# Spreading dx from three bf16 parts: one product over 96 stacked rows, or three products over 32 rows each

## Chip, cores and metric

One Trainium2 chip; the kernel runs on all 8 of its cores, each with a batch of 4 images of the 32, and no core talks to another. The metric is the device time of the slowest core in microseconds (us), as the median of several runs.

## What is computed

The reference is one layer of an image model. For each image: a token reduction (4x4 pixels to one token by attention over the 16 pixels), then a pair of state-space scans (one forward, one backward, each with its own weights) beside a depthwise convolution, then 16 gated experts. The part around the change is the scan:

```python
dt = softplus(proj[..., :DI_] + dt_b)
dA = exp(dtt[..., None] * A)
h = h * dA + dtt[..., None] * Bt[:, :, None, :] * xt[..., None]
y = einsum('bhpn,bhn->bhp', h, Ct)
```

with 8 heads, 16 channels p in a head, 16 states n. The recurrence over the 256 tokens runs for every (head, state) pair and every p.

## The kernel before

Each engine has its own program, and semaphores order them. The order of the work is written out by hand: the tables `PE_AT`, `ACT_AT`, `DVE_AT` and `POOL_AT` (lines 50 to 73) say after which pair of p a side step is issued.

The first stage (lines 208 to 696) is the token attention, one step per two images. Then comes the "tower": four rounds r (forward for the two image pairs, then backward). In a round, 16 recurrences (one for each p) of 128 partitions (16 states x 8 heads) by 512 columns (2 images x 256 tokens) are done in 8 pairs. For one pair:

- SyncE's queue lands dt for two p, copied to all 16 states, from `dt_rows` in HBM (`land_dt`, line 1458, 512 KB). There are 8 landing slots, so the landing of pair i waits until the decay of pair i-4 has read its slot.
- ScalarE makes two decays exp(dt*A) of it (`decay`, line 1091).
- TensorE spreads dx = dt*xi, which has one row for each (p, head), to 128 partitions in PSUM (`spread_dx`, lines 829 and 833), into one of two sets of two banks.
- VectorE multiplies by B in PSUM (`inject`, line 1259) and runs the recurrence (`scan`, line 1267). A scan frees the two banks for the pair after the next.
- GpSimd multiplies the states by C (`times_c`, line 1195), and TensorE sums them over the states (`sum_states`, line 852).

dx is held exactly as three bf16 parts (high, middle, low): ScalarE rounds the high and middle part (lines 1074, 1078), GpSimd subtracts (lines 999, 1003; VectorE in round 0). The products that spread it come in two kinds. For p 0 to 3 three products over 128 rows accumulate, one for each part, by `psel`. For p 4 to 15, one product over 96 rows, by `rsel`, reads `t.rows`, in which SyncE's queue has stacked the three parts as 3 x 32 rows (`stack_dx`, line 1467, three copies of 128 KB in each round). SyncE issues them after landings 0 and 1 of a round and ahead of landing 2, and each waits for its part; the queue is in order, so landing 2 waits with them.

Beside the pairs, each round carries a chain that makes the input of the next: `gated` on VectorE (line 1275) waits for the last sum of states; `project_out` on TensorE (863); a square on ScalarE (1018), issued behind the decays of pair 3; `variance` on TensorE (796); a logarithm and an exponential on ScalarE (1024, 1026); `scale` on VectorE (1249); `project_in` of xi and z on TensorE (806), issued behind the spread of pair 3 and `skip` (845); Silu on ScalarE (1034, 1042); the decays of pair 4; softplus (1051 to 1059); and on GpSimd dt and dx (988, 995). In round 3 the chain ends in `add_backward` (1293), `centre` (790), square, `variance` and `scale`.

After round 3 comes the expert stage, two passes of 16 experts.

Of the kernel before, what the change touches and what calls it, by code (L numbers as in the profile page):

```python
# [20 lines left out]
BF16 = mybir.dt.bfloat16  # L21
# [13 lines left out]
SP = DI // HEADS  # L35
# [63 lines left out]
class Core:  # L99


    def __init__(self, nc):
        self.nc = nc
        self.sems = {}
        self.weights_in = nc.alloc_semaphore("weights_in")
        self.out_written = nc.alloc_semaphore("out_written")
        self.pack = nc.alloc_sbuf_tensor("pack", [128, PACKED], F32)
        self.bsel = nc.alloc_sbuf_tensor("bsel", [128, 4 * 128], F16)
        self.rsel = nc.alloc_sbuf_tensor("rsel", [96, 4 * 128], BF16)
        self.psel = nc.alloc_sbuf_tensor("psel", [128, 4 * 128], BF16)  # L110
        self.wq = nc.alloc_sbuf_tensor("wq_folded", [128, 128], F32)
        self.wk = nc.alloc_sbuf_tensor("wk_folded", [128, 128], F32)
        self.wv = nc.alloc_sbuf_tensor("wv_folded", [128, 128], F32)
        self.cols = nc.alloc_sbuf_tensor("cols", [128, 16], F32)
        self.neg_a = nc.alloc_sbuf_tensor("neg_a", [128, 2 * SP], F32)
        self.h = nc.alloc_sbuf_tensor("h", [128, COLS], F32)
        self.x = nc.alloc_sbuf_tensor("x_norm", [128, COLS], F32)
        self.wo_centred = nc.alloc_sbuf_tensor("wo_centred", [128, C], F32)
        self.w_raw = nc.alloc_sbuf_tensor("w_raw", [128, 2 * EXPERTS * HID], F32)
        self.ident = nc.alloc_sbuf_tensor("ident", [128, 128], F32)  # L120
        self.w3 = nc.alloc_sbuf_tensor("w3", [128, EXPERTS * C], F32)
# [34 lines left out]

def attention_and_tower(core, xin, params, bsel, rsel, psel, weights, out):

# [49 lines left out]
    with nc.Block() as block:  # L208
        @block.sync
        def _(sp):  # L210
            def load_pixels(s):
                for c in range(KCH):
                    sp.dma_start(xt[s][:, chunk(c)], xin[s][:, chunk(c)]).then_inc(S(f"x_in{s}_{c}"), 16)

            load_pixels(0)
            sp.dma_start(core.pack[:, 0:EARLY], params[:, 0:EARLY]).then_inc(S("params_in"), 16)
            load_pixels(1)
            sp.dma_start(core.pack[:, EARLY:], params[:, EARLY:]).then_inc(S("late_params_in"), 16)
            sp.dma_start(core.bsel[:, :], bsel).then_inc(S("late_params_in"), 16)
            sp.dma_start(core.rsel[:, :], rsel).then_inc(S("late_params_in"), 16)  # L220
            sp.dma_start(core.psel[:, :], psel).then_inc(S("late_params_in"), 16)
            for kept, source in zip((core.w_raw, core.ident, core.w3), weights):
                sp.dma_start(kept[:, :], source).then_inc(core.weights_in, 16)
            tower_sync(sp, core, t, tower_sem, out)
# [40 lines left out]
        def _(act):  # L265
# [85 lines left out]
            base(0)  # L351
            act.wait_ge(S("late_params_in"), 64)
            act.activation(core.neg_a[:, 0:SP], p("f_alog"), ACT.Exp)
# [5 lines left out]
        def _(dve):  # L359
# [35 lines left out]
            def fold_late():  # L395

                dve.wait_ge(S("late_params_in"), 64)
                for i, d in enumerate("fb"):
# [142 lines left out]
        def _(pe):  # L541
# [23 lines left out]
            def fold_late():  # L565
                pe.wait_ge(S("late_params_in"), 64)
                pe.wait_ge(S("q_scaled"), STEPS)
# [131 lines left out]
class Tower:  # L699
# [4 lines left out]
    def __init__(self, core):  # L704
# [5 lines left out]
        self.soft, self.dt, self.dx, self.rest = (take(WIDE) for _ in range(4))  # L710
        self.parts = [take(WIDE // 2, BF16) for _ in range(3)]
        self.rows = [take(4 * WIDE // 2, BF16)]
        self.landing = take(LANDINGS * WIDE)
        self.decay = take(DECAYS * WIDE)

        for pair in (self.xi, self.zs, self.bm, self.cm):
            pair.append(take(WIDE))
        self.rows.append(take(4 * WIDE // 2, BF16))
        self.conv = take(COLS)
# [59 lines left out]
def tower_tensor(pe, core, t, S):  # L779
# [36 lines left out]
    def spread_dx(r, i):  # L816

        for k in (2 * i, 2 * i + 1):
            n = SP * r + k
            j, m = divmod(k, 4)  # L820
            if k == 0:
                pe.wait_ge(S("dx_part"), 3 * (r + 1))
            if k == 4:
                pe.wait_ge(S("dx_rows"), 48 * (r + 1))
            if n >= 4:
                pe.wait_ge(S("scan"), n - 3)
            if k < 4:
                for part in range(3):
                    mm = pe.matmul(wide(t.dx_bank, n, 1), core.psel[:, 128 * k:128 * k + 128], t.parts[part],  # L829
                                   start=(part == 0), stop=(part == 2))  # L830
                mm.then_inc(S("dx_mm"), 1)
                continue
            pe.matmul(wide(t.dx_bank, n, 1), core.rsel[:, 128 * j:128 * j + 128],  # L833
                      t.rows[r % 2][0:96, m * WIDE:(m + 1) * WIDE], start=True, stop=True).then_inc(S("dx_mm"), 1)

# [147 lines left out]
def tower_chain(engine, t, S):  # L983
# [13 lines left out]
    def part_rest(r):  # L997
        engine.wait_ge(S("dx_part"), 3 * r + 1)
        engine.tensor_tensor(t.rest, t.dx, t.parts[0], ALU.subtract).then_inc(S("dx_rest"), 1)

    def part_low(r):
        engine.wait_ge(S("dx_part"), 3 * r + 2)
        engine.tensor_tensor(t.parts[2], t.rest, t.parts[1], ALU.subtract).then_inc(S("dx_part"), 1)  # L1003

# [3 lines left out]
def tower_scalar(act, core, t, S):  # L1008
# [60 lines left out]
    def part_high(r):  # L1069
        act.wait_ge(S("dx"), r + 1)  # L1070
        if r >= 1:
            act.wait_ge(S("dx_rows"), 48 * r)
            act.wait_ge(S("dx_mm"), SP * (r - 1) + 4)
        act.activation(t.parts[0], t.dx, ACT.Copy).then_inc(S("dx_part"), 1)

    def part_middle(r):
        act.wait_ge(S("dx_rest"), r + 1)
        act.activation(t.parts[1], t.rest, ACT.Copy).then_inc(S("dx_part"), 1)

# [362 lines left out]
def tower_sync(sp, core, t, S, out):  # L1442
# [17 lines left out]

    def stack_dx(r):

        if r >= 2:
            sp.wait_ge(S("dx_mm"), SP * (r - 1))
        for i in range(3):
            sp.wait_ge(S("dx_part"), 3 * r + i + 1)
            sp.dma_start(t.rows[r % 2][32 * i:32 * i + 32, :].rearrange("r (m c) -> r m c", m=4), t.parts[i])\
              .then_inc(S("dx_rows"), 16)

    for r in range(4):  # L1470
        save_dt(r)
        land_dt(r, 0)
        land_dt(r, 1)
        stack_dx(r)
        for i in range(2, PAIRS):
            land_dt(r, i)
# [34 lines left out]

def program(nc, xin, params, bsel, rsel, psel, ident, wmoe, w3, out):
    core = Core(nc)
    with core.stage():
        attention_and_tower(core, xin, params, bsel, rsel, psel, (wmoe, ident, w3), out)

# [101 lines left out]
```

## Time and profile before

| | us |
|---|---|
| median of 3 runs | 307.24 (305.3 to 308.26) |
| the profiled execution, its own time | 304.65 |
| its span, slowest core (core 2) | 302.7 |
| spans of the 8 cores | 294.6 to 302.7 |

The profile is of one execution of the slowest core. Its span runs from the first to the last instruction; the own time of that execution is 1.95 us longer. A row of the timeline that merges several instructions (x2, x6) runs from the first start to the last end. The trace shows an fp32 product as two instructions.

### The profile page before, as it was taken

The page shows a single profiled execution, that of the slowest core. Times are in us where ns is not written, and L with a number is a line of the kernel's source. Part 1 is how long each engine was busy: PE and PEld are TensorE (multiplying, and loading weights), DVE is VectorE, ACT ScalarE, POOL GpSimd, SP SyncE. Part 2 cuts the span into 40 slices and gives each one's busy share as a digit, 9 for nine tenths or more (in the row PEclk, how much of TensorE's full clock was granted, in tenths as well). Part 3 has the DMA queues.
Part 4 walks back from the last instruction along what each step waited for, and adds up shares of the span by engine and source line. Part 5 has one row for each costly group of instructions (what it writes and reads, how often), then busy time and mean ns, then how long its engine had stood idle before and what let it go on. Part 6 is the DMA issues. An engine that isn't in the chain of part 4 may idle for free.

```text
span 302.7 us, 2631 instructions; the slowest of 8 cores (294.6 to 302.7 us)
## 1 busy us (share of the span) xinstructions
PE 208.8 (69%) x804; PEld 73.6 (24%) x804; DVE 216.9 (72%) x231; ACT 146.5 (48%) x218; POOL 160.7 (53%) x100
## 2 busy tenths in 40 slices
PE   0099998893277647566947778385916399999993
PEld 0072242421123312112411142011301023233331
DVE  0637457978886696998999799887699935844542
ACT  1521675323639249794694448635450029333330
POOL 0019006004130053997459933998956456888882
PEclk9999999999579955968795859768555569999999
DMA  6999200000000798599408890499500265639720
GB/s 123 336 289 344 92 0 0 1 0 0 1 2 35 161 210 187 144 184 250 114 35 186 211 211 2 122 163 241 116 0 4 71 207 141 141 111 238 179 48 17
DMA packets 12145, 37.22 MB, mean 123 GB/s; under 512 B 1348, under 2 KB 3684, under 8 KB 11876
## 3 DMA queue, kind: packets, MB, share of 16 engines
q1 hardware_dynamic: 12132, 37.06, 49.4%
q8 instruction: 6, 0.10, 0.1%
q14 instruction: 7, 0.06, 0.1%
HBM read 34.11 MB, written 1.38 MB: 117 GB/s over the span
## 4 chain that ended last, share of the span: by engine, by line
PE 34%; DVE 25%; DMA 15%; ACT 10%; issue 7%; POOL 5%; SPq 1%; POOLq 0%; DVEq 0%; ACTq 0%
DMA arena<-dt_rows 11%; DVE arena L1267 5%; PE psum L903 5%; PE psum L894 5%; PE psum L599 5%; PE psum L895 4%; DMA arena<-in_xin 4%; POOL arena L1195 3%; DVE psum L1259 3%; DVE arena L458 3%; ACT arena L1091 3%; PE psum L806 2%; DVE arena L419 2%; PE psum L547 2%; PE psum L845 2%
## 5 line engine op out<-in xcount | busy, mean ns | idle before, releaser
L1195 POOL TENSOR_TENSOR arena<-arena 128x1024 f32<-128x1024 f32 (+1 forms) x36 | 75.7, 2114 | 44.0 <-DVE arena L1267 42.6
L1267 DVE TENSOR_TENSOR_SCAN arena<-arena,psum 128x1024 f32<-128x1024 f32 (+1 forms) x36 | 73.4, 2047 | 8.2 <-ACT arena L1091 4.0
L1091 ACT ACTIVATE arena<-arena,neg_a 128x510 f32<-128x510 f32 x64 | 41.8, 709 | 29.6 <-DMA arena<-dt_rows 27.9
L1214 POOL TENSOR_TENSOR arena<-arena 128x512 f32<-128x512 f32 x32 | 40.6, 1271 | 13.2 <-ACT arena L1122 13.2
L1259 DVE TENSOR_TENSOR psum<-psum,arena 128x1024 f32<-128x1024 f32 x32 | 38.9, 1216 | 3.8 <-PE psum L829 2.9
L1122 ACT ACTIVATE arena<-psum 128x512 f32<-128x512 f32 x32 | 19.0, 597 | 37.9 <-PE psum L895 37.8
L1376 DVE TENSOR_TENSOR arena<-psum,arena 128x512 f32<-128x512 f32 x32 | 21.9, 690 | 20.3 <-POOL arena L1214 19.1
L833 PE MATMUL psum<-arena,rsel 96*128 96x512 bf16 x48 | 20.2, 513 | 20.3 <-DVE arena L1267 15.6
L852 PE MATMUL psum<-arena,pack 128*32 128x512 f32 x128 | 25.1, 868 | 13.1 <-POOL arena L1195 13.1
L894 PE MATMUL psum<-arena 128*128 128x512 f16 x64 | 25.5, 398 | 4.7 <-DVE arena L1267 4.7
L895 PE MATMUL psum<-arena 128*128 128x512 f16 x64 | 25.3, 395 | 0.0
L903 PE MATMUL psum<-arena,w 128*64 128x256 f32 x128 | 20.5, 404 | 1.6 <-DVE arena L1376 1.6
L829 PE MATMUL psum<-arena,psel 128*128 128x512 bf16 x48 | 15.6, 479 | 5.9 <-POOL arena L1003 3.3
L250 POOL TENSOR_TENSOR arena<-arena 128x1024 f32<-128x1024 f32 x2 | 4.7, 2356 | 27.4 <-ACT arena L328 27.4
L599 PE MATMUL psum<-arena,wk_folded 128*128 128x512 f32 x32 | 15.5, 622 | 3.1 <-DVE arena L433 3.1
L814 PE MATMUL psum<-arena,pack 128*128 128x512 f32 x24 | 14.1, 688 | 4.3 <-ACT arena L1034 3.4
L599 PE MATMUL psum<-arena,wv_folded 128*128 128x512 f32 x32 | 15.1, 604 | 1.2 <-ACT arena L307 0.7
L234 POOL TENSOR_TENSOR arena<-arena 128x2048 f32<-128x2048 f32 x1 | 4.5, 4522 | 21.1 <-DMA arena<-in_xin 21.1
L307 ACT ACTIVATE arena<-psum 128x1024 f32<-128x1024 f32 x8 | 8.2, 1023 | 13.9 <-PE psum L599 13.9
L833 PEld LDWEIGHTS psum<-arena,rsel 96*128 96x128 bf16 x48 | 3.9, 110 | 37.9 <-DVE arena L1267 23.7
L806 PE MATMUL psum<-x_norm,pack 128*128 128x256 f32 x32 | 10.9, 497 | 3.2 <-DVE x_norm L1249 3.2
L555 PE MATMUL psum<-arena,pack 128*128 128x128 f32 x6 | 1.6, 448 | 15.9 <-DVE arena L380 15.9
(168 smaller groups left out, 329.8 us busy)
## 6 DMA issues: line engine op xcount, KB each, us to landing
arena<-dt_rows SPq DMA_DIRECT2D x32, 512.0 KB, 7.8
arena<-d_rows SPq DMA_DIRECT2D x14, 512.0 KB, 5.4
arena<-in_xin SPq DMA_DIRECT2D x8, 512.0 KB, 11.1
w_raw<-in_wmoe SPq DMA_DIRECT2D x1, 2048.0 KB, 21.8
arena<-arena SPq DMA_DIRECT2D x12, 128.0 KB, 7.3
pack<-in_params SPq DMA_DIRECT2D x1, 1178.0 KB, 17.1
dt_rows<-arena SPq DMA_DIRECT2D x4, 256.0 KB, 2.0
arena<-d_rows SPq DMA_DIRECT2D x4, 256.0 KB, 4.8
```

The costliest lines, as they stand in the source:

```text
L599: mm = pe.matmul(dst[:, b * BANK:(b + 1) * BANK], weights, source[:, b * BANK:(b + 1) * BANK], start=True, stop=True)
L833: pe.matmul(wide(t.dx_bank, n, 1), core.rsel[:, 128 * j:128 * j + 128], t.rows[r % 2][0:96, m * WIDE:(m + 1) * WIDE], start=True, stop=Tru ...
L852: mm = pe.matmul(t.y_bank[r % 2][32 * m:32 * m + 32, :], p("ysel", 32 * j, 32), wide(t.state, 4 * quad + m, 1), start=False, stop=(j == 3))
L894: pe.matmul(bank[n % len(bank)], t.w_high[:, at:at + HID], t.tokens[j], start=True, stop=False)
L895: pe.matmul(bank[n % len(bank)], t.w_low[:, at:at + HID], t.tokens[j], start=False, stop=True).then_inc(S(name), 1)
L903: mm = pe.matmul(t.y_bank[j][64 * q:64 * q + 64, 0:T], core.w3[:, 64 * e:64 * e + 64], t.hidden[n % HIDDENS][:, q * T:(q + 1) * T], start= ...
L1091: act.activation(by_seq(wide(t.decay, n, 1))[:, :, 1:T], by_seq(wide(t.landing, n, 1))[:, :, 1:T], ACT.Exp, scale=core.neg_a[:, at:at + 1] ...
L1195: pool.tensor_tensor(part, part, t.cm[r % 2].unsqueeze(1).to_broadcast([128, w, WIDE]), ALU.mult).then_inc(S("ch"), w)
L1214: pool.tensor_tensor(part, part, wide(t.landing, n, 1), ALU.mult).then_inc(S("act_d"), 1)
L1259: dve.tensor_tensor(pair, pair, t.bm[r % 2].unsqueeze(1).to_broadcast([128, 2, WIDE]), ALU.mult).then_inc(S("inject"), 2)
L1267: dve.tensor_tensor_scan(wide(t.state, n, w), wide(t.decay, n, w), wide(t.dx_bank, n, w), 0.0, ALU.mult, ALU.add)\
L1376: dve.tensor_tensor(t.hidden[n % HIDDENS], t.h2_bank[n % 4], t.act_h[n % ACTS], ALU.mult).then_inc(S("hidden"), 1)
```

## The change

Every p is now spread by three accumulating products over 32 rows: the 32 rows of the parts that hold its group j of four p, against the same 32 rows of `psel`. `t.rows`, `rsel` and the copies that filled them are gone. As products read the parts nearly to the end of a round, the parts have two sets of buffers, used in turn.

```diff
@@ Tower.__init__
-        self.parts = [take(WIDE // 2, BF16) for _ in range(3)]
-        self.rows = [take(4 * WIDE // 2, BF16)]
+        self.parts = [[take(WIDE // 2, BF16) for _ in range(3)] for _ in range(2)]
@@ spread_dx
             if k == 0:
                 pe.wait_ge(S("dx_part"), 3 * (r + 1))
-            if k == 4:
-                pe.wait_ge(S("dx_rows"), 48 * (r + 1))
             if n >= 4:
                 pe.wait_ge(S("scan"), n - 3)
-            if k < 4:
-                for part in range(3):
-                    mm = pe.matmul(wide(t.dx_bank, n, 1), core.psel[:, 128 * k:128 * k + 128], t.parts[part],
-                                   start=(part == 0), stop=(part == 2))
-                mm.then_inc(S("dx_mm"), 1)
-                continue
-            pe.matmul(wide(t.dx_bank, n, 1), core.rsel[:, 128 * j:128 * j + 128],
-                      t.rows[r % 2][0:96, m * WIDE:(m + 1) * WIDE], start=True, stop=True).then_inc(S("dx_mm"), 1)
+            group = slice(32 * j, 32 * j + 32)
+            for part in range(3):
+                mm = pe.matmul(wide(t.dx_bank, n, 1), core.psel[group, 128 * m:128 * m + 128], t.parts[r % 2][part][group, :],
+                               start=(part == 0), stop=(part == 2))
+            mm.then_inc(S("dx_mm"), 1)
@@ part_high
-        if r >= 1:
-            act.wait_ge(S("dx_rows"), 48 * r)
-            act.wait_ge(S("dx_mm"), SP * (r - 1) + 4)
+        if r >= 2:
+            act.wait_ge(S("dx_mm"), SP * (r - 1))
@@ tower_sync
-    def stack_dx(r):
-
-        if r >= 2:
-            sp.wait_ge(S("dx_mm"), SP * (r - 1))
-        for i in range(3):
-            sp.wait_ge(S("dx_part"), 3 * r + i + 1)
-            sp.dma_start(t.rows[r % 2][32 * i:32 * i + 32, :].rearrange("r (m c) -> r m c", m=4), t.parts[i])\
-              .then_inc(S("dx_rows"), 16)
-
     for r in range(4):
         save_dt(r)
-        land_dt(r, 0)
-        land_dt(r, 1)
-        stack_dx(r)
-        for i in range(2, PAIRS):
+        for i in range(PAIRS):
             land_dt(r, i)
@@ kernel
-    rsel = np.concatenate([r96[:, None] % 32 == 8 * j + i[None] % 8 for j in range(4)], 1)
-    psel = np.concatenate([r128[:, None] == 4 * (i[None] % 8) + m for m in range(4)], 1)
+    psel = np.concatenate([r128[:, None] % 32 == 4 * (i[None] % 8) + m for m in range(4)], 1)
```

The load of `rsel` (96 KB) goes too, and the three waits for the late parameters count 48 instead of 64.

SyncE's queue, round 0 and the start of round 1, before (1447 saves dt, 1458 lands it, 1467 stacks a part):

```order
L1447 DMA dt_rows<-arena 128x512 [waits tower_dt]
L1458 DMA arena<-dt_rows 128x1x1024 [waits tower_dt_saved]
L1458 DMA arena<-dt_rows 128x1x1024
L1467 DMA arena<-arena 32x4x512 [waits tower_dx_part] x3
L1458 DMA arena<-dt_rows 128x1x1024 x2
L1458 DMA arena<-dt_rows 128x1x1024 [waits tower_decay] x4
L1447 DMA dt_rows<-arena 128x512 [waits tower_dt]
```

The same place now (1437 saves, 1448 lands):

```order
L1437 DMA dt_rows<-arena 128x512 [waits tower_dt]
L1448 DMA arena<-dt_rows 128x1x1024 [waits tower_dt_saved]
L1448 DMA arena<-dt_rows 128x1x1024 x3
L1448 DMA arena<-dt_rows 128x1x1024 [waits tower_decay] x4
L1437 DMA dt_rows<-arena 128x512 [waits tower_dt]
```

The first four landings now follow each other with nothing between.

TensorE in round 1, from the spread of pair 2 to the input projections of the next round, before (833 spreads, 863 is `project_out`, 796 `variance`, 845 `skip`, 806 `project_in`):

```order
L833 MATMUL psum<-arena,rsel 128x512 [waits tower_scan,tower_dx_rows]
L833 MATMUL psum<-arena,rsel 128x512 [waits tower_scan]
L863 MATMUL psum<-arena,wo_centred 64x256 [waits tower_c_out,tower_gated]
L863 MATMUL psum<-arena,wo_centred 64x256
L796 MATMUL psum<-arena,pack 128x256 [waits tower_b_out,tower_squares]
L833 MATMUL psum<-arena,rsel 128x512 [waits tower_scan] x2
L845 MATMUL psum<-arena,pack 128x512 [waits tower_z]
L806 MATMUL psum<-x_norm,pack 128x256 [waits tower_x_ready]
```

The same place now (823 spreads, 854 is `project_out`, 792 `variance`, 836 `skip`, 802 `project_in`):

```order
L823 MATMUL psum<-arena,psel 128x512 [waits tower_scan]
L823 MATMUL psum<-arena,psel 128x512 x2
L823 MATMUL psum<-arena,psel 128x512 [waits tower_scan]
L823 MATMUL psum<-arena,psel 128x512 x2
L854 MATMUL psum<-arena,wo_centred 64x256 [waits tower_c_out,tower_gated]
...
L792 MATMUL psum<-arena,pack 128x256 [waits tower_b_out,tower_squares]
L823 MATMUL psum<-arena,psel 128x512 [waits tower_scan]
L823 MATMUL psum<-arena,psel 128x512 x2
L823 MATMUL psum<-arena,psel 128x512 [waits tower_scan]
L823 MATMUL psum<-arena,psel 128x512 x2
L836 MATMUL psum<-arena,pack 128x512 [waits tower_z]
L802 MATMUL psum<-x_norm,pack 128x256 [waits tower_x_ready]
```

Where two products stood ahead of `project_out`, and two ahead of `skip`, there are six.

## Rows read from the trace of the kernel before

**Rows 1.** Busy time by engine in 103 to 241.9 us; columns PE, PEld, DVE, ACT, POOL, clock, DMA:
```profile
103.00:241.90 138.90, 87.38 (x281) 26.05 (x278) 120.42 (x96) 77.53 (x120) 97.71 (x52) 0.69 0.62 138
```
**Rows 2.** Timeline of SyncE's queue, round 0: start us, us, line:
```profile
97.84 1.28 SPq L1458 DMA_DIRECT2D arena<-dt_rows  x2
99.17 2.00 SPq L1467 DMA_DIRECT2D arena<-arena  x3
101.21 17.57 SPq L1458 DMA_DIRECT2D arena<-dt_rows  x6
```
**Rows 3.** Timeline of ScalarE, round 0: start us, us, line [idle before, releaser]:
```profile
103.97 1.33 ACT L1091 ACTIVATE arena<-arena,neg_a 128x510 f32<-128x510 f32 x2 [4.71 <-DMA arena<-dt_rows]
106.41 1.33 ACT L1091 ACTIVATE arena<-arena,neg_a 128x510 f32<-128x510 f32 x2 [1.12 <-DMA arena<-dt_rows]
111.10 1.33 ACT L1091 ACTIVATE arena<-arena,neg_a 128x510 f32<-128x510 f32 x2 [3.36 <-DMA arena<-dt_rows]
...
116.91 1.33 ACT L1091 ACTIVATE arena<-arena,neg_a 128x510 f32<-128x510 f32 x2
```
**Rows 4.** Timeline of VectorE, scan of pair 3 of round 0:
```profile
118.32 2.29 DVE L1267 TENSOR_TENSOR_SCAN arena<-arena,psum 128x1024 f32<-128x1024 f32 x1 [2.39 <-ACT arena L1091]
```
**Rows 5.** Timeline of TensorE, six products of pairs 0 and 1 of round 1:
```profile
131.39 2.72 PE L829 MATMUL psum<-arena,psel 128*128 128x512 bf16 x6 [2.60 <-DVE arena L1267]
...
135.26 1.47 PE L829 MATMUL psum<-arena,psel 128*128 128x512 bf16 x6
```
**Rows 6.** Timeline of TensorE, round 1, the rows of the order above:
```profile
138.56 0.59 PE L833 MATMUL psum<-arena,rsel 96*128 96x512 bf16 x2 [0.25 <-DVE arena L1267]
139.13 0.65 PE L863 MATMUL psum<-arena,wo_centred 128*64 128x256 f32 x4
141.87 1.22 PE L796 MATMUL psum<-arena,pack 128*128 128x256 f32 x2 [2.09 <-ACT arena L1018]
142.89 1.06 PE L833 MATMUL psum<-arena,rsel 96*128 96x512 bf16 x2
143.74 1.92 PE L845 MATMUL psum<-arena,pack 128*128 128x512 f32 x2
145.45 3.25 PE L806 MATMUL psum<-x_norm,pack 128*128 128x256 f32 x8
```
**Rows 7.** Timeline of ScalarE, the same place:
```profile
140.13 1.33 ACT L1091 ACTIVATE arena<-arena,neg_a 128x510 f32<-128x510 f32 x2 [0.89 <-DMA arena<-dt_rows]
141.36 0.45 ACT L1018 ACTIVATE arena<-psum,cols 128x256 f32<-128x256 f32 x1
```
**Rows 8.** TensorE's busy time and granted clock (third column from the right) by stretches:
```profile
134.50:141.20 6.70, 4.51 (x28) 0.99 (x20) 6.37 (x6) 3.60 (x6) 5.34 (x5) 1.00 0.88 225
141.80:148.00 6.20, 6.13 (x12) 3.80 (x13) 4.63 (x4) 2.70 (x5) 2.68 (x2) 0.50 0.94 217
```
**Rows 9.** Timeline of TensorE, the same kinds of products at the full clock:
```profile
99.77 1.99 PE L806 MATMUL psum<-x_norm,pack 128*128 128x256 f32 x8 [1.77 <-DVE x_norm L1249]
...
150.06 1.12 PE L814 MATMUL psum<-arena,pack 128*128 128x512 f32 x2
```
**Rows 10.** Timeline of VectorE, the gate and scale of rounds 2 and 3:
```profile
172.19 0.69 DVE L1275 TENSOR_TENSOR arena<-psum,arena 128x512 f32<-128x512 f32 x1 [1.61 <-PE psum L852]
...
176.78 0.48 DVE L1249 SCALAR_TENSOR_TENSOR x_norm<-psum,cols,arena 128x256 f32<-128x256 f32 x1 [0.35 <-ACT arena L1026]
...
216.54 0.42 DVE L1249 SCALAR_TENSOR_TENSOR x_norm<-psum,arena 128x256 f32<-128x256 f32 x1 [2.24 <-ACT arena L1026]
```
**Rows 11.** Timeline of TensorE, last pair of round 1 and round 3 ahead of centre:
```profile
161.31 1.03 PE L833 MATMUL psum<-arena,rsel 96*128 96x512 bf16 x2
...
210.35 1.03 PE L833 MATMUL psum<-arena,rsel 96*128 96x512 bf16 x2 [2.91 <-DVE arena L1267]
```
**Rows 12.** Span and mean granted clock by core:
```profile
core 3: 302.5 us, clock 0.812
...
core 6: 294.6 us, clock 0.870
```

More of the change, by code:

```diff
@@ L108, in __init__ @@
         self.bsel = nc.alloc_sbuf_tensor("bsel", [128, 4 * 128], F16)
-        self.rsel = nc.alloc_sbuf_tensor("rsel", [96, 4 * 128], BF16)
         self.psel = nc.alloc_sbuf_tensor("psel", [128, 4 * 128], BF16)
@@ L154, in bank, with attention_and_tower @@
         return self.psum[:, b * BANK:(b + n) * BANK]
-def attention_and_tower(core, xin, params, bsel, rsel, psel, weights, out):
+def attention_and_tower(core, xin, params, bsel, psel, weights, out):
     nc, p, S = core.nc, core.p, core.sem
@@ L219, in _ @@
             sp.dma_start(core.bsel[:, :], bsel).then_inc(S("late_params_in"), 16)
-            sp.dma_start(core.rsel[:, :], rsel).then_inc(S("late_params_in"), 16)
             sp.dma_start(core.psel[:, :], psel).then_inc(S("late_params_in"), 16)
@@ L351, in _ @@
             base(0)
-            act.wait_ge(S("late_params_in"), 64)
+            act.wait_ge(S("late_params_in"), 48)
             act.activation(core.neg_a[:, 0:SP], p("f_alog"), ACT.Exp)
@@ L395, in fold_late @@
             def fold_late():
-                dve.wait_ge(S("late_params_in"), 64)
+                dve.wait_ge(S("late_params_in"), 48)
                 for i, d in enumerate("fb"):
@@ L565, in fold_late @@
             def fold_late():
-                pe.wait_ge(S("late_params_in"), 64)
+                pe.wait_ge(S("late_params_in"), 48)
                 pe.wait_ge(S("q_scaled"), STEPS)
@@ L717, in __init__ @@
             pair.append(take(WIDE))
-        self.rows.append(take(4 * WIDE // 2, BF16))
         self.conv = take(COLS)
@@ L998, in part_rest @@
         engine.wait_ge(S("dx_part"), 3 * r + 1)
-        engine.tensor_tensor(t.rest, t.dx, t.parts[0], ALU.subtract).then_inc(S("dx_rest"), 1)
+        engine.tensor_tensor(t.rest, t.dx, t.parts[r % 2][0], ALU.subtract).then_inc(S("dx_rest"), 1)
     def part_low(r):
         engine.wait_ge(S("dx_part"), 3 * r + 2)
-        engine.tensor_tensor(t.parts[2], t.rest, t.parts[1], ALU.subtract).then_inc(S("dx_part"), 1)
+        engine.tensor_tensor(t.parts[r % 2][2], t.rest, t.parts[r % 2][1], ALU.subtract).then_inc(S("dx_part"), 1)
     return add_dt, times_xi, part_rest, part_low
@@ L1070, in part_high @@
         act.wait_ge(S("dx"), r + 1)
-        if r >= 1:
-            act.wait_ge(S("dx_rows"), 48 * r)
-            act.wait_ge(S("dx_mm"), SP * (r - 1) + 4)
-        act.activation(t.parts[0], t.dx, ACT.Copy).then_inc(S("dx_part"), 1)
+        if r >= 2:
+            act.wait_ge(S("dx_mm"), SP * (r - 1))
+        act.activation(t.parts[r % 2][0], t.dx, ACT.Copy).then_inc(S("dx_part"), 1)
     def part_middle(r):
         act.wait_ge(S("dx_rest"), r + 1)
-        act.activation(t.parts[1], t.rest, ACT.Copy).then_inc(S("dx_part"), 1)
+        act.activation(t.parts[r % 2][1], t.rest, ACT.Copy).then_inc(S("dx_part"), 1)
     def decay(r, i):
@@ L1509, in tower_sync, with program @@
     sp.wait_ge(core.out_written, 32)
-def program(nc, xin, params, bsel, rsel, psel, ident, wmoe, w3, out):
+def program(nc, xin, params, bsel, psel, ident, wmoe, w3, out):
     core = Core(nc)
     with core.stage():
-        attention_and_tower(core, xin, params, bsel, rsel, psel, (wmoe, ident, w3), out)
+        attention_and_tower(core, xin, params, bsel, psel, (wmoe, ident, w3), out)
 def kernel(**inputs):
@@ L1549 @@
     bsel = np.concatenate([(i[:, None] // 32 == g) & (i[:, None] % 16 == i[None] // 8) for g in range(4)], 1)
-    r96 = np.arange(96)
-    rsel = np.concatenate([r96[:, None] % 32 == 8 * j + i[None] % 8 for j in range(4)], 1)
     r128 = np.arange(128)
-    psel = np.concatenate([r128[:, None] == 4 * (i[None] % 8) + m for m in range(4)], 1)
+    psel = np.concatenate([r128[:, None] % 32 == 4 * (i[None] % 8) + m for m in range(4)], 1)
     def ph(w):
@@ L1603 @@
     arrays = {"xin": x[0], "params": params,
-              "bsel": bsel.astype(np.float16), "rsel": rsel.astype(mybir.dt.np(BF16)), "psel": psel.astype(mybir.dt.np(BF16)),
+              "bsel": bsel.astype(np.float16), "psel": psel.astype(mybir.dt.np(BF16)),
               "ident": np.eye(128).astype(f32),
```

## The prediction, made before the changed kernel was run

> **What bounds the kernel now.** I read the windows first, then each engine's timeline. The change touches only the tower's scan stage, 103 to 241.9 us of the slowest core. There VectorE is busy 120.4 of 138.9 us, TensorE 87.4, ScalarE 77.5, GpSimd 97.7 [rows 1]. So VectorE sets the pace, and what can be won or lost is in its 18.5 us of idle time and in what could make it wait more. Three kinds of idle time matter here.
>
> First, landings. ScalarE waits for landed dt before its decays in round 0: 4.71, 1.12 and 3.36 us [rows 3]. SyncE's queue shows why the third wait is long: two landings at 97.84, then the three stack copies at 99.17, and only at 101.21 the third landing [rows 2]. The late decays of pair 2 push the table load, three Silus, second table load and decays of pair 3, and VectorE idles 2.39 us before the scan of pair 3 [rows 4].
>
> Second, the side chain from `gated` to `scale`. In round 1 `project_out` ends at 139.78 (139.13 + 0.65), but the square that reads it starts at 141.36, because it stands behind the decays of pair 3, which waited for their landing [rows 6, 7]. In rounds 2 and 3 VectorE idles 1.61 us ahead of a gate, 0.35 and 2.24 us ahead of a scale [rows 10].
>
> Third, TensorE. It isn't the bound by its busy time, but it works in order, and side steps stand behind spreads. Its clock is at times 2.4 GHz (1.00 in the rows) and at times 1.2 GHz (0.50): between 134.5 and 141.2 it was granted 1.00 while busy 4.51 of 6.7 us; then it idled 2.09 us before line 796, and in 141.8 to 148.0 it was granted 0.50 though busy 6.13 of 6.2 us [rows 6, 8]. Six three-part products of a pair took 2.72 us at the one and 1.47 at the other [rows 5].
>
> **The change part by part.** Terms are in us, plus for time won.
>
> *A. Stack copies leave the queue, round 0: +2.2.* Landing 2 is issued right behind landing 1, about 2.0 us earlier (101.21 against 99.17), and 3 x 128 KB no longer run ahead of it. Landings 0 and 1 released their decays 2.44 us apart (103.97, 106.41), so the third would come at about 108.9 in place of 111.10 [rows 3]. Everything on ScalarE up to the decays of pair 3 moves by that 2.2, and VectorE has 2.39 of idle time to give [rows 4]. What is late next is VectorE itself. Softplus for round 1 follows on the same engine and moves as well, so the gain reaches the next round. Ends: 1.7 (if the landings share bandwidth more than I think) and 2.6.
>
> *B. Round 1, `gated` to `scale`: +0.6.* The landing of pair 2 no longer waits for the last part, so ScalarE has no reason to be in the decays of pair 3 at 139.8; the square gains 141.36 - 139.78 = 1.6 [rows 6, 7]. Against it, the spread of pair 2 ahead of `project_out` has six products in place of two. At the full clock that is 1.47 against 0.59 [rows 5, 6], 0.9 more; the rest is 0.7, and I take 0.6. At half clock it would be 2.72 in place of 0.59 and `project_out` slower: -0.5 at the low end.
>
> *C. Round 1, spread of pair 3 ahead of `skip` and `project_in`: 0, between -1.7 and +1.6.* Two products took 1.06, `skip` 1.92, the projections 3.25, all at half clock [rows 6]. If the clock is still half, six products cost 2.72 - 1.06 = 1.7 more, and this shifts Silu, decays of pair 4 and softplus, for which GpSimd's dt and so the next gate wait. If the added products keep the engine at the full clock, the spread costs 1.47 - 1.06 = 0.4 more, but `skip` takes about 1.12 (two fp32 instructions over 512 columns, line 814) and the projections 1.99 [rows 9]: 0.8 and 1.3 won, net +1.6 to +1.7. The added 0.9 us of work falls into just the stretch in which the engine went idle before the clock fell; but it doesn't fill the gap of 2.09. The trace can't tell which, so I take the middle.
>
> *D. Round 2: +0.1 for `gated` to `scale` (VectorE idles only 0.35 there [rows 10], so no more can be given back), and 0 for its pair 3, with the ends of C.* At half clock `gated` to `scale` loses 0.9, of which VectorE's idle time takes in 0.4: -0.5.
>
> *E. Round 3, spread of pair 3 ahead of `centre`: -1.0, between -1.7 and +1.1.* TensorE idles 2.91 us before that spread [rows 11], and the added work ahead fills only 0.9 of it, so half clock is likelier than in C. The chain spread, `skip`, `centre`, square, `variance`, root, `scale` is one on which VectorE already idles 2.24 us [rows 10], so the 1.7 goes straight to the end. At the full clock the same shortening of `skip`, `centre` and `variance` (0.8, and some 0.7 for the two) outweighs the 0.4.
>
> *F. The other spreads: 0.* 96 products are added in all (12 p x 2 more x 4 rounds), at 2.72/6 or 1.47/6 each 23 to 44 us of TensorE work [rows 5]. The cover is VectorE's own pair: a scan frees the banks, and the next inject on them is due one inject and one scan later, 1.22 + 2.29 = 3.5 us; six products at 2.72 fit, if nothing else stands ahead of them in the queue. Pairs 0 and 1 of each round have shown this since before: they are already made of six products. If a sum of states (late from GpSimd) stands ahead, as at the last pair of rounds 1 and 2, up to 1.7 is lost at that pair, but the gate behind it waits 1.61 for GpSimd anyway [rows 10], which takes it in. Low end: -1.5 in sum.
>
> *G. Parts in two sets, one load of 96 KB less: 0.* No part row waits for a buffer in the trace, and the new wait of the high part (products of two rounds ago) has long been met when it is issued. The `rsel` load is hidden under the token stage.
>
> Sum: 2.2 + 0.6 + 0 + 0.1 - 1.0 = 1.9 won. The profiled execution took 304.65 of its own time, span 302.7 and 1.95 around it; so 302.75 of its own. It lies 2.6 below the median of the runs shown, 307.24, and the same 1.9 gives 305.3.
>
> One price no row here shows: no product of this kernel reads only 32 rows. The nearest row is the six over 128 rows, and I price by it; 96 rows (1.06 for two at half clock) cost per product about the same as 128. The Trainium skill (TensorEngine Tiling (Array Packing), Key Properties) says that changing between tilings drains TensorE, and here the spread changes it before and after each pair. [...]
>
> **The rivals.**
>
> *R1, the full clock: about 300.0.* The 23 us and more of added work keep TensorE from the gaps in which its clock fell. For it: the two stretches of rows 8, and the cores: core 3 at mean clock 0.812 spans 302.5, core 6 at 0.870 only 294.6 [rows 12]. Against it: gaps that come from waits for GpSimd and from the chain itself stay, and the slowest of 8 cores counts. Worked out: A 2.2, B 0.6, C 1.6, D 1.7, E 1.1, together 7.2, so 307.24 - 7.2 = 300.0. The Trainium skill says the same in general (TensorE: Matmul & The Clock Gate, Why this matters for your kernels): gaps between bursts of matmuls return the clock to its low level. By that rule alone the time would be R1's; that the gap in front of line 796 was followed by the half clock agrees with it.
>
> *R2, TensorE's queue in the side chain: about 311.1, slower.* The mechanism is the six products ahead of each side step at half clock. It decides once the clock is 0.50 whenever the spread of pair 3 starts, in all three rounds. Worked out: A 2.2, B -0.5, C -1.7, D -0.5 and -1.7, E -1.7, together -3.9: 307.24 + 3.9 = 311.1. For it: the clock was 0.50 at pair 3 of round 1 [rows 8], and by their durations (1.03) also at pair 3 of round 3 [rows 11]. Against: the same work raises the clock sooner once it runs.
>
> *R3, the landings gain nothing: about 307.5.* The change does shorten the queue, but landing 2 isn't due to the queue but to the bandwidth of 4 x 512 KB at once. Then A is 0.4 or so and the rest cancels. For it: the DMA engines were about fully busy in that stretch, judged by the landings 2.4 us apart. Against: the stack's 384 KB were part of that.
>
> **How the numbers follow.** My forecast, with mixed clock, 303 to 307.5: 0.39. R1, below 303: 0.31. R2, above 309: 0.18. R3, 307 to 309: 0.12. About 1%, 3.1 us, is what a measurement of this kernel can tell from no change. Faster by more than that is below 304.2: R1 and a quarter of my own, 0.41. Slower, above 310.3: R2 almost whole, 0.17. Same: 0.42. The range reaches from just below R1 to R2: 299 to 311.5, with about 2 in 10 outside of it. Because cases of both signs matter, the likeliest one's own range is 303 to 307.5.
>
> **What would show each step.** A: the decays of pair 2 of round 0 some 5 us after the first, not 7.1, and no idle time above 0.5 before the scan of pair 3. B: the square of round 1 right behind `project_out`. C, D, E: six products in 1.3 to 1.5 us with `skip` near 1.1 (full clock), or 2.6 to 2.7 with `skip` near 1.9 (half) at pair 3 of rounds 1 to 3; and the mean clock of 103 to 240, 0.69 before. F: idle time of VectorE put down to line 823 before injects. Wrong would be: products over 32 rows that start more than 0.45 us apart at half clock or 0.25 at full; a clock above 0.85 over the whole stage (R1); or injects that wait for the spread in most pairs.

## The result, and the profile after

The changed kernel takes 321.25 us (median of 4 runs), the kernel before on the same chip 307.11: the ratio is 1.046, with a 95% interval of 1.040 to 1.052. That is 14 us slower where 1.9 us faster was forecast, and outside of the range given. In some executions the cores of one die show a lower clock than the others and take longer: the ratios leave these out, and the profile of the kernel before is of such an execution (median span 302.4 us on one die, 297.6 on the other), so a difference to that profile comes out somewhat too small.

The profiled execution of the changed kernel has a span of 318.0 us on its slowest core, 15.3 more than before. Nearly all of it is in the scan stage: from the first inject to the end of the last scan it lasts from 104.08 to 257.8 us, 153.7, where it was 103.19 to 241.9, 138.7.

Windows of the changed kernel's slowest core (columns as in [rows 1]; the granted clock is the third from the right): three long stretches around the starts of rounds 1, 2 and 3, one between the first two, and the whole stage.

```profile
137.60:156.80 19.20, 18.62 (x51) 6.19 (x50) 14.27 (x11) 4.79 (x8) 10.21 (x6) 0.52 0.43 96
156.90:163.50 6.60, 6.60 (x27) 2.04 (x26) 5.62 (x4) 6.37 (x10) 0.79 (x2) 1.00 0.00 0
169.70:191.50 21.80, 21.23 (x58) 5.59 (x55) 14.74 (x12) 9.04 (x14) 14.47 (x8) 0.50 0.83 188
207.30:240.00 32.70, 30.53 (x84) 8.45 (x80) 22.42 (x27) 13.97 (x22) 27.16 (x14) 0.50 0.54 124
103.00:257.80 154.80, 130.77 (x381) 37.34 (x379) 120.88 (x96) 78.07 (x120) 97.96 (x52) 0.61 0.50 117
```

Against [rows 1] one column stands out. VectorE, ScalarE and GpSimd are busy for as long as before (120.9, 78.1, 98.0 us), TensorE for 130.8 in place of 87.4, and its clock is 0.61 in place of 0.69. TensorE works almost without a gap in the three long stretches, and is still granted 0.50 to 0.52, that is 1.2 GHz nearly all of the time. In the last of them it is busy 30.5 of 32.7 us and never leaves it. Products over 32 rows also ran at the full clock, though: in 156.9 to 163.5 it was granted 1.00.

TensorE's timeline of the changed kernel at the place of [rows 6], and around the last pair of round 1:

```profile
144.02 2.73 PE L823 MATMUL psum<-arena,psel 32*128 32x512 bf16 x6
146.69 1.12 PE L854 MATMUL psum<-arena,wo_centred 128*64 128x256 f32 x4
148.39 1.22 PE L792 MATMUL psum<-arena,pack 128*128 128x256 f32 x2 [0.57 <-ACT arena L1009]
149.54 2.73 PE L823 MATMUL psum<-arena,psel 32*128 32x512 bf16 x6
152.20 2.08 PE L836 MATMUL psum<-arena,pack 128*128 128x512 f32 x2
154.07 2.85 PE L802 MATMUL psum<-x_norm,pack 128*128 128x256 f32 x8
156.85 1.46 PE L823 MATMUL psum<-arena,psel 32*128 32x512 bf16 x6
...
163.61 1.46 PE L823 MATMUL psum<-arena,psel 32*128 32x512 bf16 x6
167.91 1.94 PE L843 MATMUL psum<-arena,pack 128*32 128x512 f32 x8 [2.84 <-POOL arena L1185]
169.78 5.42 PE L823 MATMUL psum<-arena,psel 32*128 32x512 bf16 x12
```

Six products over 32 rows take what six over 128 rows took [rows 5]: 2.73 at half clock, 1.46 at the full. The price of one product was right. What was wrong is which of the two levels it runs at. The last rows show how the clock was lost in round 1: six products in 1.46 us at the full clock, then 2.84 us in which TensorE waited for GpSimd ahead of a sum of states (843), then half clock.

VectorE's groups of the changed kernel in 103 to 257.8 us (last column: idle time before them and who ended it), and below them its wait before the scale of round 3 and one of its injects, the last of round 1:

```profile
L1257 DVE TENSOR_TENSOR_SCAN arena<-arena,psum 128x1024 f32<-128x1024 f32 (+1 forms) x36 | 73.4, 2047 | 7.7 <-ACT arena L1081 3.7 <-DVE psum L1249 1.6 <-PE psum L843 0.2
L1249 DVE TENSOR_TENSOR psum<-psum,arena 128x1024 f32<-128x1024 f32 x32 | 39.0, 1218 | 11.3 <-PE psum L823 11.3
...
L1265 DVE TENSOR_TENSOR arena<-psum,arena 128x512 f32<-128x512 f32 x3 | 2.1, 692 | 5.7 <-PE psum L843 5.7
L1239 DVE SCALAR_TENSOR_TENSOR x_norm<-psum,cols,arena 128x256 f32<-128x256 f32 x2 | 1.0, 484 | 4.2 <-ACT arena L1017 4.2
```

```profile
172.62 1.23 DVE L1249 TENSOR_TENSOR psum<-psum,arena 128x1024 f32<-128x1024 f32 x1 [2.57 <-PE psum L823]
...
231.67 0.42 DVE L1239 SCALAR_TENSOR_TENSOR x_norm<-psum,arena 128x256 f32<-128x256 f32 x1 [4.24 <-ACT arena L1017]
```

The same groups of the kernel before, in 103 to 241.9 us:

```profile
L1267 DVE TENSOR_TENSOR_SCAN arena<-arena,psum 128x1024 f32<-128x1024 f32 (+1 forms) x36 | 73.4, 2047 | 8.2 <-ACT arena L1091 4.0 <-DVE psum L1259 2.0
L1259 DVE TENSOR_TENSOR psum<-psum,arena 128x1024 f32<-128x1024 f32 x32 | 38.9, 1216 | 3.8 <-PE psum L829 2.9 <-PE psum L833 0.8
...
L1275 DVE TENSOR_TENSOR arena<-psum,arena 128x512 f32<-128x512 f32 x3 | 2.1, 692 | 3.2 <-PE psum L852 3.2
L1249 DVE SCALAR_TENSOR_TENSOR x_norm<-psum,cols,arena 128x256 f32<-128x256 f32 x2 | 1.0, 484 | 1.7 <-ACT arena L1026 1.7
```

So the idle time added in front of VectorE's work splits like this: injects that wait for their spread 11.3 - 3.8 = 7.5 us; scales 4.2 + 4.24, against 1.7 and 2.24 [rows 10] in the same two groups before, so 4.5; gates 5.7 - 3.2 = 2.5. Together 14.5, of the 15.0 us of the stage; the waits of scans fell by 0.5, from 8.2 to 7.7. Eight of the 32 injects waited for their spread, and 7.7 of their 11.3 us are three waits of 2.60, 2.57 and 2.56: pair 5 of round 0 and the last pairs of rounds 1 and 2.

The landings did what was forecast. ScalarE's decays of the changed kernel, round 0:

```profile
105.43 1.33 ACT L1081 ACTIVATE arena<-arena,neg_a 128x510 f32<-128x510 f32 x2 [5.39 <-DMA arena<-dt_rows]
107.66 1.33 ACT L1081 ACTIVATE arena<-arena,neg_a 128x510 f32<-128x510 f32 x2 [0.90 <-DMA arena<-dt_rows]
109.87 1.33 ACT L1081 ACTIVATE arena<-arena,neg_a 128x510 f32<-128x510 f32 x2 [0.88 <-DMA arena<-dt_rows]
...
115.67 1.33 ACT L1081 ACTIVATE arena<-arena,neg_a 128x510 f32<-128x510 f32 x2
```

The third pair of decays starts 4.4 us after the first, and took 7.1 before [rows 3]; the fourth 10.2 after it, and took 12.9.

### The profile page after: what moved, and what is told of

It reads as the page before. It is cut to its first block, busy times and chain, and to the rows that moved or that the text cites. A ratio compares the mean times of both kernels' runs of the same rounds, so it can differ in the third digit from the quotient of the medians.

```text
span 318.0 us, 2803 instructions; the slowest of 8 cores (314.8 to 318.0 us)
## 1 busy us (share of the span) xinstructions
PE 251.3 (79%) x900; PEld 84.4 (27%) x900; DVE 218.1 (69%) x231; ACT 147.0 (46%) x218; POOL 161.1 (51%) x100
## 4 chain that ended last, share of the span: by engine, by line
PE 53%; DVE 21%; POOL 6%; ACT 6%; DMA 6%; issue 5%; POOLq 0%; SPq 0%; DVEq 0%; ACTq 0%
PE psum L823 14%; PE psum L843 7%; PE psum L894 5%; PE psum L597 5%; PE psum L885 5%; PE psum L886 4%; DVE arena L1257 4%; POOL arena L1185 4%; DMA arena<-in_xin 3%; PE psum L836 3%; DVE arena L417 2%; DMA arena<-dt_rows 2%; PE psum L802 2%; DVE psum L1249 2%; DVE arena L456 2%
## 5 line engine op out<-in xcount | busy, mean ns | idle before, releaser
L823 PE MATMUL psum<-arena,psel 32*128 32x512 bf16 x192 | 72.8, 542 | 12.8 <-DVE arena L1257 12.8
L1249 DVE TENSOR_TENSOR psum<-psum,arena 128x1024 f32<-128x1024 f32 x32 | 39.0, 1218 | 11.3 <-PE psum L823 11.3
L823 PEld LDWEIGHTS psum<-arena,psel 32*128 32x128 bf16 x192 | 20.1, 119 | 71.0 <-issue 46.4
L843 PE MATMUL psum<-arena,pack 128*32 128x512 f32 x128 | 28.4, 976 | 6.1 <-POOL arena L1185 6.1
L885 PE MATMUL psum<-arena 128*128 128x512 f16 x64 | 25.2, 394 | 4.0 <-DVE arena L1257 4.0
L886 PE MATMUL psum<-arena 128*128 128x512 f16 x64 | 24.9, 389 | 0.0
L802 PE MATMUL psum<-x_norm,pack 128*128 128x256 f32 x32 | 9.9, 457 | 3.2 <-DVE x_norm L1239 3.2
L885 PEld LDWEIGHTS psum<-arena 128*128 128x128 f16 x64 | 6.4, 99 | 22.2 <-ACT arena L1112 8.9
```

What stands on the lines that cost most here:

```text
L823: mm = pe.matmul(wide(t.dx_bank, n, 1), core.psel[group, 128 * m:128 * m + 128], t.parts[r % 2][part][group, :], start=(part == 0), stop=( ...
L843: mm = pe.matmul(t.y_bank[r % 2][32 * m:32 * m + 32, :], p("ysel", 32 * j, 32), wide(t.state, 4 * quad + m, 1), start=False, stop=(j == 3))
L885: pe.matmul(bank[n % len(bank)], t.w_high[:, at:at + HID], t.tokens[j], start=True, stop=False)
L886: pe.matmul(bank[n % len(bank)], t.w_low[:, at:at + HID], t.tokens[j], start=False, stop=True).then_inc(S(name), 1)
L1249: dve.tensor_tensor(pair, pair, t.bm[r % 2].unsqueeze(1).to_broadcast([128, 2, WIDE]), ALU.mult).then_inc(S("inject"), 2)
```

## The experiments

The question was why the clock fell though TensorE had more to do. Two theories stood: R, that the number of rows of the products matters, and N, that the number of products does. All times below are medians of all executions. A ratio is to the kernel before on the same chip, whose median was 307.11 beside the changed kernel and 304.8 to 305.5 beside the others; between runs on different chips the ratio compares better than the times. The clock is that of the slowest core of the profiled execution.

| kernel | us | ratio (95% interval) | clock of 103 to 242 us |
|---|---|---|---|
| before | 307.11 | 1 | 0.69 |
| the changed kernel | 321.25 | 1.046 (1.040 to 1.052) | 0.62 |
| e1: three products, 128 rows | 303.25 | 0.998 (0.995 to 1.001) | 0.90 |
| e3: three products, 64 rows | 320.77 | 1.057 (1.048 to 1.066) | 0.62 |
| e4: before, each 96-row product three times | 306.69 | 1.010 (1.006 to 1.015) | 0.82 |
| e11: one of three over 128 rows, two over 32 | 326.17 | 1.072 (1.062 to 1.082) | 0.62 |
| e5: one product, 32 rows | 307.23 | 1.005 (1.001 to 1.010) | 0.63 |
| e6: one product, 128 rows | 303.09 | 0.999 (0.996 to 1.003) | 0.67 |
| e2: before, stack behind later landings | 305.66 | 1.007 (1.002 to 1.011) | 0.69 |
| e12: e1 with the stack copies | 305.23 | 1.003 (0.998 to 1.009) | 0.89 |
| e8: e1, side chain first | 300.65 | 0.987 (0.980 to 0.995) | 0.88 |
| e9: before, side chain first | 299.99 | 0.985 (0.977 to 0.994) | 0.74 |
| e10: changed kernel, side chain first | 315.73 | 1.037 (1.031 to 1.044) | 0.65 |

### e1: the same products over 128 rows

```diff
@@ kernel
-psel = np.concatenate([r128[:, None] % 32 == 4 * (i[None] % 8) + m for m in range(4)], 1)
+psel = np.concatenate([r128[:, None] == 32 * j + 4 * (i[None] % 8) + m for j in range(4) for m in range(4)], 1)
@@ spread_dx
-            group = slice(32 * j, 32 * j + 32)
...
-    mm = pe.matmul(wide(t.dx_bank, n, 1), core.psel[group, 128 * m:128 * m + 128], t.parts[r % 2][part][group, :],
+    mm = pe.matmul(wide(t.dx_bank, n, 1), core.psel[:, 128 * k:128 * k + 128], t.parts[r % 2][part],
```

> The changed kernel, but each of the three products reads all 128 rows of its part (psel has 16 column groups, zero outside of the 32 rows). Same number of products, same 512 columns, no stack. Theory R (products over 32 rows do not bring the clock up, so the added products run at 1.2 GHz and the queue of TensorE becomes the bound): mean clock of the scan stage rises from 0.61 to 0.8 or more, six products near 1.5 us in most pairs, time 300 to 306. Rival N (it is the number of products, whatever their rows): clock and time as in the changed kernel, 319 to 323.

Measured: 303.25 us. The clock of the stage and TensorE's side chain of round 2:

```profile
103.00:242.00 139.00, 93.42 (x393) 31.99 (x395) 120.99 (x98) 77.79 (x120) 99.44 (x54) 0.90 0.54 132
```

```profile
175.26 1.46 PE L822 MATMUL psum<-arena,psel 128*128 128x512 bf16 x6
176.56 1.02 PE L835 MATMUL psum<-arena,pack 128*128 128x512 f32 x2
177.42 1.89 PE L802 MATMUL psum<-x_norm,pack 128*128 128x256 f32 x8
```

The number of products, their columns, their order and every wait are those of the changed kernel; the rows read are all that differ (and 384 KB more of `psel`, loaded under the token stage). The clock went from 0.62 to 0.90, the stage from 153.7 to 135.0 us, and 18 us of the median went (by the ratios 4.8%). N is out. This is also the clock of rival R1: spread 1.46, `skip` 1.02, projections 1.89. But its 300.0 did not follow: at 0.998 (0.995 to 1.001) the kernel is no faster than the one before by what the interval can tell.

### e3 and e4: 64 rows and 96 rows

e3 takes slices of 64 rows, with 8 column groups in `psel`. e4 starts from the kernel before:

```diff
-            pe.matmul(wide(t.dx_bank, n, 1), core.rsel[:, 128 * j:128 * j + 128],
-                      t.rows[r % 2][0:96, m * WIDE:(m + 1) * WIDE], start=True, stop=True).then_inc(S("dx_mm"), 1)
+            for again in range(3):
+                mm = pe.matmul(wide(t.dx_bank, n, 1), core.rsel[:, 128 * j:128 * j + 128],
+                               t.rows[r % 2][0:96, m * WIDE:(m + 1) * WIDE], start=True, stop=True)
+            mm.then_inc(S("dx_mm"), 1)
```

> The changed kernel, but each product reads 64 rows (8 column groups in psel). Theory R: between the changed kernel and the 128-row one, 303 to 318, since more of the array's rows work. Rival N: 319 to 323.

> The kernel before, but each stacked product over 96 rows is issued three times (the last one counts; the same result). The stack copies stay. Theory R: 96 rows keep the clock up, so the 96 added products cost little, 303 to 311. Rival N: as much as the change lost and what the stack costs on top, 320 to 325.

```profile
103.00:242.00 139.00, 122.09 (x352) 36.25 (x350) 105.02 (x83) 76.24 (x116) 89.65 (x48) 0.62 0.50 125
```

```profile
103.00:242.00 139.00, 103.84 (x388) 34.89 (x388) 118.02 (x97) 77.40 (x119) 94.41 (x50) 0.82 0.62 140
```

The first row is the stage of e3, the second that of e4. 64 rows gave nothing over 32, against R's expectation of something in between; 320.77 lies in N's range, which e1 and e4 rule out. e4 has the same 192 products as the changed kernel, 144 of them over 96 rows and 48 over 128, and the stack on top. It gave most of what 128 rows give, and loses 1% where the changed kernel loses 4.6%, inside R's range.

### e5 and e6: one product for each p

```diff
-            for part in range(3):
+            for part in range(1):
```

with start and stop both true, over 32 rows (e5) and over 128 (e6).

> The changed kernel with one product for each p in place of three, over 32 rows; leaves out the middle and low part of dx in the products (they are still made). 64 spreading products in all, fewer than the 96 of the kernel before, and no stack. Theory R (rows): even with so little work the clock stays lower than in the kernel before (stage mean below 0.65), and the time is 303 to 310. Rival N (number of products): the queue is as short as it can be, so 298 to 303, clock as before.

> The same one product for each p, but over 128 rows; leaves out the middle and low part of dx. Theory R: clock of the stage above that of the 32-row twin by 0.05 or more, time 299 to 304 and 2 us or more below the twin. Rival N: the same as the twin within 1 us.

e5 came out as R expected: its clock is 0.63, below the 0.69 of the kernel before, though it has 64 spreading products where that has 96. e6 is 4.1 us below e5 on the same chip (the ratios, 0.999 and 1.005, have intervals that overlap by a little, but the slowest of ten executions of e6, 303.78, is below the fastest of e5, 303.88). The clock differs by 0.04, a little less than the 0.05 expected. So with a third of the products the rows still matter, but far less. And rows are not all: e6 has its spreading products over 128 rows like e1, but a third of them, and its clock is 0.67 in place of 0.90. That it is the gaps which the missing work leaves is a reading of these two figures, not shown by itself.

### e11: rows mixed inside a group of three

The high part's product reads 128 rows, the other two read their 32.

> The 128-row kernel, but of each three products only that of the high part is over 128 rows, those of the middle and low part over 32. Theory R with an effect in steps (as 64 rows did nothing): stage clock 0.60 to 0.68, 315 to 322. Rival (it goes in proportion to the rows that work): clock 0.70 or more, 306 to 315.

It is the slowest of all, 326.17 us, 5 above the changed kernel and beyond both expectations. TensorE's timeline of e11 at the same place of round 1:

```profile
147.74 3.07 PE L824 MATMUL psum<-arena,psel 128*128 128x512 bf16 x6
150.74 1.12 PE L855 MATMUL psum<-arena,wo_centred 128*64 128x256 f32 x4
...
160.79 1.77 PE L824 MATMUL psum<-arena,psel 128*128 128x512 bf16 x6
```

Six products take 3.07 where six of one kind take 2.73, and 1.77 where they take 1.46. There are three changes of rows inside the six, so one costs 0.10 to 0.11 us at either clock. The Trainium skill (TensorEngine Tiling (Array Packing), Key Properties) says that a change of the tiling mode drains TensorE; the added time agrees with it. The clock did not move in proportion to the rows (0.62).

### e2 and e12: the stack alone

```diff
-        land_dt(r, 0)
-        land_dt(r, 1)
+        first = 4 if r == 0 else 3
+        for i in range(first):
+            land_dt(r, i)
         stack_dx(r)
```

is e2, on the kernel before. e12 is e1 with `stack_dx` at its old place, into a buffer that nobody reads.

> The kernel before, but SyncE's queue issues the stack copies behind landing 3 in round 0 and behind landing 2 in rounds 1 to 3. Tests term A (and the landing half of B) alone. My theory: the landings were worth 2 to 3 us, so 304 to 305.5; VectorE's idle 2.39 us before the scan of pair 3 of round 0 goes. Rival (landings gain nothing): 306.5 to 308.

> The 128-row kernel with the stack copies put back into SyncE's queue at their old place, read by nobody. Gives the price of the stack alone. Theory (term A holds): round 0 as before, decays of pair 2 some 7 us after the first and not 4 to 5, VectorE idle 2 us before the scan of pair 3, 1.5 to 3 us slower than the 128-row kernel, 304.5 to 306. Rival: the stack costs nothing at the end, 302.5 to 304.

e2 missed: 305.66, 0.7% above the kernel before. Its decays come early, and the idle time before the scan of pair 3 is gone as expected, but now the stack is late: TensorE waited for it 8.68 us, until 113.53, before the products of pair 2; VectorE's inject of pair 2 in round 0 in e2:

```profile
114.67 1.23 DVE L1259 TENSOR_TENSOR psum<-psum,arena 128x1024 f32<-128x1024 f32 x1 [2.55 <-PE psum L833]
```

The wait moved from the landing to the stack; e2 is no test of term A. e12 is one, and its 305.23 is in the range expected of term A. Its decays, and its scan of pair 3:

```profile
105.61 1.33 ACT L1082 ACTIVATE arena<-arena,neg_a 128x510 f32<-128x510 f32 x2 [3.27 <-DMA arena<-dt_rows]
...
112.67 1.33 ACT L1082 ACTIVATE arena<-arena,neg_a 128x510 f32<-128x510 f32 x2 [3.41 <-DMA arena<-dt_rows]
```

```profile
119.89 2.29 DVE L1258 TENSOR_TENSOR_SCAN arena<-arena,psum 128x1024 f32<-128x1024 f32 x1 [1.75 <-ACT arena L1082]
```

The third decays are again 7.1 us behind the first (3.9 in e1), and VectorE idles 1.75 us before pair 3. By the ratios the stack costs 0.0055 of 305, 1.7 us, but the two intervals overlap by a little: the local effect is shown, its size at the end only in direction.

### e8, e9, e10: the side chain ahead of the spreads

In rounds 1 to 3 the spread of pair 2 is issued behind `project_out`, and that of pair 3 behind `skip` and `project_in` (in round 3 behind `skip`, `centre` and `variance`):

```diff
             for k in range(PAIRS):
-                if k + 2 < PAIRS:
+                if r > 0 and k < 2:
+                    pass
+                elif k + 2 < PAIRS:
                     spread_dx(r, k + 2)
...
                 if k == at.get("out"):
                     project_out(r - 1)
+                if r > 0 and k == 0:
+                    spread_dx(r, 2)
...
                 if k == at.get("xi"):
                     project_in(r + 1, "xi")
                     project_in(r + 1, "z")
+                if r > 0 and k == 1:
+                    spread_dx(r, 3)
```

> The 128-row kernel (three products each), with the spread of pair 2 behind project_out and the spread of pair 3 behind skip and project_in (rounds 1, 2) or skip, centre and variance (round 3). Takes terms B to E off the side chain. If the chain is what the rest of the stage waits for: 1.4 us a round less, 299 to 301.5, below both kernels. If the gate is set by GpSimd alone: within 1 us of the 128-row kernel.

> The kernel before (stack kept) with the same order of the side chain. Here only two products stand ahead of each step, so if the order gained by taking six products off the chain, this gains 1 us or less: 303.5 to 305.5. If it gained for another reason (the clock, or skip earlier): 3 us or more, 300 to 302.

> The changed kernel (32 rows) with the same order of the side chain. If most of the loss came over the side chain (six products at half clock ahead of project_out and of project_in): 5 us or more come back, 312 to 317. If it came from injects that wait for TensorE as the bound of the whole stage: within 3 us of the changed kernel, 318 to 322.

e10 gives back 5.5 us by the medians, in the range that I had set for a loss over the side chain (by the ratios it is less, and their intervals overlap). e8 is 1.3% below the kernel before (as expected), and e9, with the old products and the old stack, 1.5%. For e9 I had expected 1 us at most, and it gained about 4.5: two products ahead of a step weren't its whole price. And this takes from e10 most of its meaning, as the order gains nearly as much where nothing was lost. The spans of all eight cores, in the executions behind the ratios, show it best, since the kernel before has the same median, 298.4 to 298.7, beside each of the experiments:

| median span of a core, us | order as it was | side chain first |
|---|---|---|
| the kernel before | 298.5 | 295.8 (e9) |
| three products, 128 rows | 298.5 (e1) | 295.5 (e8) |
| three products, 32 rows | 317.2 (the changed kernel) | 310.8 (e10) |

The order is worth 2.7, 3.0 and 6.4 us, so with the chain out of the way of the spreads the 32 rows still cost 15.0 of 18.7 us. Some 4 us of the loss hang on the order; the rest is the low clock in whatever order. In e10 the chain's own steps still run at it (`skip` 1.91, projections 2.85 in round 1). TensorE in e9 at round 2, and VectorE's scale of round 3:

```profile
173.37 0.65 PE L863 MATMUL psum<-arena,wo_centred 128*64 128x256 f32 x4 [0.81 <-DVE arena L1281]
173.96 0.60 PE L833 MATMUL psum<-arena,rsel 96*128 96x512 bf16 x2
174.67 0.70 PE L796 MATMUL psum<-arena,pack 128*128 128x256 f32 x2
175.20 1.02 PE L845 MATMUL psum<-arena,pack 128*128 128x512 f32 x2
177.30 2.00 PE L806 MATMUL psum<-x_norm,pack 128*128 128x256 f32 x8 [1.08 <-DVE x_norm L1255]
```

```profile
212.05 0.40 DVE L1255 SCALAR_TENSOR_TENSOR x_norm<-psum,arena 128x256 f32<-128x256 f32 x1
```

The spread now stands in the gap that the chain left while it waited for ScalarE, and `skip` in the wait for the scale; the projections run at the full clock (2.00 here and 1.99 in round 1, where [rows 6] have 3.25), and the 2.24 us of idle time of [rows 10] are gone. How much of the 4.5 us is order and how much is clock, these runs don't separate. Nor do they rank e8 and e9.

## Why the prediction was wrong

**C, D and E: the step that failed.** I left open whether the added products keep TensorE at the full clock, and took the middle for C and D and a value nearer to the half clock for E. The premise under this, and under R1, was that work is work. It isn't: with products over 32 rows the stage ran at 0.62, with the same over 128 at 0.90 (e1, both over 103 to 242 us). C, D and E came out at their half-clock ends or worse: the spread of pair 3 took 2.73 in each of rounds 1 to 3. D's end was also worked out too small: it takes 0.9 for the spread ahead of `project_out`, which is the price at the full clock (1.47 against 0.59 [rows 5, 6]); at half clock it is 2.73 against 0.59, and `project_out` 1.12 against 0.65, 2.6 in all. From `gated` to `scale` round 2 took 4.6 us before [rows 10] and 6.35 now, 1.8 more. B's low end leaves out the slower `project_out` in the same way, though it names it. The rule of the Trainium skill that I leaned R1 on (TensorE: Matmul & The Clock Gate, Why this matters for your kernels, that gaps between bursts return the clock to its low level) agrees with the changed kernel's row at 167.91, where half clock follows 2.84 us without work. It did not hold after each gap: in e10 TensorE idled 2.37 us before 133.00, and six products behind it took 1.47, the full clock. And it was no ground for the inverse: in 207.3 to 240 TensorE was busy 30.5 of 32.7 us, 19.1 of them with products over 32 rows, and stayed at 0.50.

**F: the term mis-sized most.** I put the other spreads at 0, low end -1.5, because six products at 2.72 fit into the 3.5 us of one pair of VectorE. They do when nothing else stands in the queue, as the prediction said itself. But sums of states, `dtp`, B and C stand in it in each round, and at half clock all of them double. At the last pair of rounds 1 and 2 the prediction saw the sum that comes late from GpSimd, put it at up to 1.7, and had the gate's wait take it in. The injects waited 2.57 and 2.56 there, and the gates behind them took nothing of it in: they waited 1.76 and 1.75, where it had been 1.61 each. Measured: 7.5 us of added waits of injects.

**R2, the slower rival, had the mechanism.** The queue at half clock is what happened, at a chance of 0.18. Its 3.9 was a chain of 6.1 less A's 2.2, with F at 0. Read from VectorE's idle time, the chain (scales and gates) cost 4.5 + 2.5 = 7.0, the scans got back 0.5 in place of 2.2, and F added 7.5: 0.9, 1.7 and 7.5 make the 10 us by which 311.1, and with it the upper end of the range, was too low. That the three fit so well is in part luck, as these are waits of one core in one execution of each kernel.

**R1 was mis-sized too.** e1 had its clock, 0.90 over the stage, and no stack, and measured 303.25, 0.998 of the kernel before: at most 0.5% won where R1 summed 7.2 us. VectorE's idle time before the scales was 3.8 us in e1 and 4.0 before, so the full clock in C, D and E shortened the wait that it was priced for hardly at all.

**A was right** at its place: third decays 4.4 us after the first in place of 7.1, and no wait before the scan of pair 3. In the changed kernel little came of it at the end (0.5 of the waits of scans), because the injects of pairs 3 to 5 of round 0 already waited for their spreads (0.49, 1.02 and 2.60 us).

**B** came out reversed. The landing half held: no decay holds up the square any more. But `project_out` ran behind six products at half clock (144.02 to 146.69), and VectorE idled 2.10 us before the scale where it had idled 1.37.

**G** held: no row shows a wait for a buffer of the parts. **The price of a product** held too: 32 rows cost the time of 128. What the sum put at nothing is the change of rows before and after each spread: e11 has 0.10 to 0.11 us for one, and `skip` right behind a spread over 32 rows took 2.08 where it took 1.92 behind one over 96 [rows 6]. For 32 pairs with two changes each that is an estimate of some 6 us of TensorE's work, worked out from e11; which part of it reached the end no run shows.

## What to carry to other kernels

In this kernel a product over 32 rows took as long as one over 128 at the same clock, and a stage full of them came out dearer than with wider ones padded with zeros: where TensorE's clock decides, try the full 128 rows with a zero-padded stationary operand before counting products. A gap-free queue is no proof of the full clock; read the granted clock of the stretch. And in an in-order queue put the steps of the longest chain ahead of bulk work that is due later: that alone was worth 1.5% here, with no change to the work.

## What the runs showed of the hardware

- TensorE stayed at 1.2 GHz (granted 0.50 to 0.52) through stretches of 19 to 33 us in which it was busy 93 to 97% of the time, where 45 to 64% of its busy time was products of bf16 over 32 rows. With 64 rows the clock of the stage was the same (0.62). With three of four spreading products over 96 rows and the rest over 128 it was 0.82, with all over 128 rows 0.90.
- Products over 32 rows can run at the full clock: the changed kernel was granted 1.00 in 156.9 to 163.5 us.
- A change between products over 128 rows and over 32 rows cost 0.10 to 0.11 us, at both clock levels (e11).
